# One ring of three PSUM banks for the attention stage, and queries and keys computed one period earlier

### What is the reference?

```python
def _L0_attn_ref(x, ln_g, ln_b, w_qkv, b_qkv, w_rel, w_out, b_out):
    b, t, dim = x.shape                     # 64, 82, 256
    hd, H = w_rel.shape                     # 16, 16
    ...
    xn = (x - mu) * jax.lax.rsqrt(var + LN_EPS) * ln_g + ln_b
    qkv = (xn @ w_qkv + b_qkv).reshape(b, t, 3, H, hd)
    ...
    scores = jnp.einsum('bhqd,bhkd->bhqk', q, k) * scale
    ...
    attn = jax.nn.softmax(scores + bias, axis=-1)
    out = jnp.einsum('bhqk,bhkd->bhqd', attn, v)
    out = jnp.transpose(out, (0, 2, 1, 3)).reshape(b, t, dim)
    return out @ w_out + b_out
```

### What does the change do?

The bank `psP` of the probability transposes goes, and `psQ` has three banks in place of two, so that the number of banks is the same. The transposes (`turn`) take their place in one ring with `xT`, `val`, `project` and `qk`; a use waits for the reader of the use three places before. Apart from that, product `j` of a quarter's queries and keys is issued one period earlier: the first one of quarter 1 ahead of the first period, and the last of each quarter in the third period of the four before, not the fourth. VectorE's reading (`read_qk`) moves with it.

```diff
@@ -663,15 +663,17 @@
         return [(a, 0, first)] + ([(0, first, size - first)] if first < size else [])
 
 
-    uses = [("xT", 0), ("xT", 1), ("xT", 2)] + [("qk", j) for j in range(4)] + [("val", 0), ("xT", 3), ("xT", 4), ("xT", 5)]
+    uses = [("xT", 0), ("xT", 1), ("xT", 2)] + [("qk", j) for j in range(4)] + [("val", 0), ("xT", 3), ("xT", 4), ("xT", 5), ("qk", 4)]
     for b in range(NB + 3):
-        uses += [("xT", n) for n in turned(b)]
+        earlier = [("turn", 4 * (b - 1) + g) for g in range(HG)] if 0 <= b - 1 < NB else []
+        uses += earlier[0:1] + [("xT", n) for n in turned(b)]
         uses += [("val", n) for n in valued(b)]
-        uses += [("project", n) for n in projected(b)]
-        if b // 4 + 1 < NQ:
-            uses.append(("qk", 4 * (b // 4 + 1) + b % 4))
+        uses += earlier[1:2] + [("project", n) for n in projected(b)] + earlier[2:3]
+        if (b + 1) // 4 + 1 < NQ:
+            uses.append(("qk", 4 * ((b + 1) // 4 + 1) + (b + 1) % 4))
+        uses += earlier[3:4]
     place = {use: k for k, use in enumerate(uses)}
-    by_act = {use: 1 + sum(u[0] != "qk" for u in uses[:k]) for k, use in enumerate(uses) if use[0] != "qk"}
+    by_act = {use: 1 + sum(u[0] not in ("qk", "turn") for u in uses[:k]) for k, use in enumerate(uses) if use[0] not in ("qk", "turn")}
     by_dve = {use: 1 + sum(u[0] == "qk" for u in uses[:k]) for k, use in enumerate(uses) if use[0] == "qk"}
 
     with ExitStack() as ctx:
@@ -700,13 +702,12 @@
         attT = sb("attT", [128, 2, RA]); rden = sb("rden", [T, NH, 1])
         po = sb("po", [128, 2, C])
         psS = ctx.enter_context(nc.psum_tensor("psS", [128, HG, 512], F32))
-        psP = ctx.enter_context(nc.psum_tensor("psP", [128, 512], F32))
-        psQ = ctx.enter_context(nc.psum_tensor("psQ", [128, 2, 512], F32))
+        psQ = ctx.enter_context(nc.psum_tensor("psQ", [128, 3, 512], F32))
         psO = ctx.enter_context(nc.psum_tensor("psO", [128, 512], F32))
         tokens = out.rearrange("b t c -> (b t) c")
 
         def bank(use):
-            return psQ[:, place[use] % 2, :]
+            return psQ[:, place[use] % 3, :]
 
         block = ctx.enter_context(nc.Block())
 
@@ -792,10 +793,12 @@
             def free(use):
 
                 k = place[use]
-                if k >= 2:
-                    before = uses[k - 2]
+                if k >= 3:
+                    before = uses[k - 3]
                     if before[0] == "qk":
                         te.wait_ge(S["psQ_dve"], by_dve[before])
+                    elif before[0] == "turn":
+                        te.wait_ge(S["probT_ready"], before[1] + 1)
                     else:
                         te.wait_ge(S["psQ_act"], by_act[before])
 
@@ -843,9 +846,9 @@
             def turn(b, g):
 
                 te.wait_ge(S["prob_ready"], 2 * b + g // 2 + 1)
-                te.wait_ge(S["probT_ready"], 4 * b + g)
+                free(("turn", 4 * b + g))
                 for s in range(4):
-                    mm = te.transpose(psP[0:T, s * T:s * T + T], prob[:, b % 2, g, s, :], ident_all[0:T, 0:T])
+                    mm = te.transpose(bank(("turn", 4 * b + g))[0:T, s * T:s * T + T], prob[:, b % 2, g, s, :], ident_all[0:T, 0:T])
                 mm.then_inc(S["turn_done"], 1)
 
             def weigh(b):
@@ -891,6 +894,7 @@
             val(0)
             for n in range(3, 6):
                 xT(n)
+            qk(1, 0)
             for b in range(NB + 3):
                 if b < NB:
                     scores(b)
@@ -910,8 +914,8 @@
                     project(n)
                 if 0 <= b - 1 < NB:
                     turn(b - 1, 2)
-                if b // 4 + 1 < NQ:
-                    qk(b // 4 + 1, b % 4)
+                if (b + 1) // 4 + 1 < NQ:
+                    qk((b + 1) // 4 + 1, (b + 1) % 4)
                 if 0 <= b - 1 < NB:
                     turn(b - 1, 3)
                 if 0 <= b - 2 < NB:
@@ -971,7 +975,7 @@
                 act.wait_ge(S["turn_done"], 4 * b + g + 1)
                 if g == 0 and b >= 2:
                     act.wait_ge(S["weigh_done"], b - 1)
-                act.activation(probT[:, b % 2, g, :, :].rearrange("p s t -> p (s t)"), psP[0:T, 0:4 * T],
+                act.activation(probT[:, b % 2, g, :, :].rearrange("p s t -> p (s t)"), bank(("turn", 4 * b + g))[0:T, 0:4 * T],
                                ACT.Copy).then_inc(S["probT_ready"], 1)
 
             for n in range(3):
@@ -1078,6 +1082,7 @@
             early = [n for n in range(NTL) if turn_at[n] - 2 < 0]
             for n in early[3:]:
                 normal_stats(n)
+            read_qk(1, 0)
             for b in range(NB + 3):
                 if b < NB:
                     shift(b, 0)
@@ -1087,8 +1092,8 @@
                 for n in turned(b + 2):
                     if n not in early:
                         normal_stats(n)
-                if b // 4 + 1 < NQ:
-                    read_qk(b // 4 + 1, b % 4)
+                if (b + 1) // 4 + 1 < NQ:
+                    read_qk((b + 1) // 4 + 1, (b + 1) % 4)
 
 
 def expert_block(nc, S, I, R, W, H, ident_all, out):
```

### What did one profiled run look like?

How to read it: one execution, slowest core, us unless ns; L and a number is a source line. 1 busy time by engine, 2 the same in 40 slices (tenths; PEclk the granted TensorE clock), 3 DMA queues, 4 the chain that set the end, 5 groups by cost and what they waited for, 6 DMA issues and landing times. The chain is left out here.

```text
span 857.2 us, 21559 instructions
## 1 busy us (share of the span) xinstructions
PE 682.6 (80%) x8354; PEld 535.9 (63%) x8354; DVE 551.1 (64%) x1189; ACT 388.2 (45%) x903; POOL 287.3 (34%) x361
## 2 busy tenths in 40 slices
PE   1879696461559999999999999999987589999960
PEld 1657543320347787777778777877775468888840
DVE  0627657843357887887787887887773246666625
ACT  1211111000035666665666666666664335555533
POOL 2475200001172433333323433331000455666333
PEclk9979899675568999999999999999997769999985
DMA  8990100005920111111111111111110422223127
GB/s 155 220 325 2 37 1 0 1 12 172 301 57 26 39 40 42 43 48 41 30 49 40 38 39 50 46 39 39 43 45 22 98 61 72 76 75 82 45 80 258
DMA packets 40784, 61.96 MB, mean 72 GB/s; under 512 B 9804, under 2 KB 27052, under 8 KB 40556
## 3 DMA queue, kind: packets, MB, share of 16 engines
q1 hardware_dynamic: 35532, 50.30, 20.8%
q0 software_dynamic: 5152, 10.29, 4.2%
HBM read 36.89 MB, written 18.00 MB: 64 GB/s over the span
## 5 line engine op out<-in xcount | busy, mean ns | idle before, releaser
L848 PE MATMUL psP<-ident_all,prob 82*82 82x82 f32 x1024 | 120.0, 240 | 21.5 <-ACT probT L974 21.5
L974 ACT ACTIVATE probT<-psP 82x328 f32<-82x328 f32 x256 | 112.7, 440 | 42.8 <-PE psP L848 42.7
L848 PEld LDWEIGHTS psP<-ident_all,prob 82*82 82x82 f32 x1024 | 90.4, 122 | 61.0 <-issue 38.4
L1037 DVE TENSOR_REDUCE mx<-psS 82x8 f32<-82x656 f32 x128 | 106.5, 832 | 34.3 <-PE psS L839 34.3
L769 POOL TENSOR_TENSOR h_flat<-h_flat,po 128x256 f32<-128x256 f32 x41 | 29.8, 727 | 259.3 <-ACT po L961 259.3
L1039 DVE TENSOR_TENSOR prob<-psS,mx 82x656 f32<-82x656 f32 x128 | 107.1, 837 | 4.4
L966 ACT ACTIVATE prob<-prob 82x656 f32<-82x656 f32 x128 | 94.3, 737 | 0.0
L816 PE MATMUL psQ<-hT,early 128*128 128x328 f32 (+10 forms) x336 | 90.0, 404 | 0.5 <-ACT hT L929 0.5
L944 ACT ACTIVATE oT<-psO 128x328 f32<-128x328 f32 x64 | 28.4, 444 | 76.6 <-PE psO L860 76.6
L816 PEld LDWEIGHTS psQ<-hT,early 128*128 128x128 f32 x336 | 55.5, 198 | 11.5 <-issue 3.0
L839 PE MATMUL psS<-kT,qT 32*82 32x82 f32 x2048 | 54.2, 243 | 10.4 <-DVE kT L1025 10.4
(11 more groups left out here) (222 smaller groups left out, 1288.5 us busy)
## 6 DMA issues: line engine op xcount, KB each, us to landing
img<-in_x SPq DMA_DIRECT2D x6, 1008.0 KB, 20.1
out<-h_flat SPq DMA_DIRECT2D x41, 128.0 KB, 2.8
fused_rows<-in_txt SPq DMA_DIRECT2D x1, 4928.0 KB
vv<-vs SPq DMA_DIRECT2D x24, 164.0 KB
h_flat<-entry_rows SPq DMA_DIRECT2D x6, 512.0 KB, 7.0
h_flat<-fused_rows SPq DMA_DIRECT2D x1, 2176.0 KB, 17.7
ex_w2a<-in_ff_w_A SPq DMA_DIRECT2D x1, 2048.0 KB, 13.8
ex_w1b<-in_ff_w_B SPq DMA_DIRECT2D x2, 1024.0 KB, 18.2
```

The costliest lines, as they stand in the source:

```text
L848: mm = te.transpose(psP[0:T, s * T:s * T + T], prob[:, b % 2, g, s, :], ident_all[0:T, 0:T])
L974: act.activation(probT[:, b % 2, g, :, :].rearrange("p s t -> p (s t)"), psP[0:T, 0:4 * T], ACT.Copy).then_inc(S["probT_ready"], 1)
L1037: v.tensor_reduce(mx[:, half, :, :], s4, X, ALU.max).then_inc(S["max_ready"], 1)
```

### What were the times without the change?

| | |
|---|---|
| Time, median of 3 runs | 854.73 us |
| Profiled execution, its own time | 858.98 us |
| Its span | 857.2 us |
| TensorE busy (matmuls) | 682.6 us, 80% |
| VectorE busy | 551.1 us, 64% |
| ScalarE busy | 388.2 us, 45% |
| GpSimd busy | 287.3 us, 34% |

### What was predicted before the run?

The prediction took TensorE to bound the attention stage and set the end. Removed waits of 21.5 and 10.4 us made 31.9; less a fifth, 25.5 us came off 854.7, giving 829 us, range 820 to 841.

### What happened to the run time?

New time over old: 0.9491, so faster.

The changed kernel took 811.64 us (median of 10 runs, 808.7 to 813.43) and the kernel before 854.48 us (median of 10, 852.79 to 858.7). The ratio is 0.9491, 95% interval 0.947 to 0.9511: faster by 42.8 us. The forecast was 829 us with a range of 820 to 841.

The account below looks back on a forecast made before the run.

Parts of the forecast that it names:

- a deduction of 6.4 us: Attention stage: a fifth off the 31.9 us, leaving 25.5, because VectorE becomes the limit in periods with few extra products.
- 21.5 us of idle time before the transposes: Attention stage: four transposes per period share one PSUM bank, each waiting for ScalarE's previous copy; 21.5 us over the run.
- 10.4 before the scores: Attention stage, every fourth period: scores wait for keys VectorE has just written; 10.4 us, removed by computing them earlier.
- The forecast's opposite case: Attention stage: ScalarE frees shared banks late, adding 0.5 us per period; 855 to 862 us; slower by over 1%: 0.02.
- The picture of the forecast: Attention periods with few extra products: VectorE, about 83% busy, becomes the limit and TensorE waits for its divided attention output.
- the sum: Attention stage: idle time shown before transposes and scores, 21.5 and 10.4 us, together 31.9 us in front of TensorE.

### Why was the prediction right in direction and too small in size?

**What the gain is made of.** The change took away TensorE's waits for PSUM readers in the attention stage, which TensorE bounds. With the old wait of each transpose for the copy of the one before put back on the three banks, the kernel took 836.95 us against 811.64: 25.3 us, the main cause. With queries and keys put back to their old period alone it took 822.8 us: 11.2 us. These make 36.5 of 42.8 us.

The forecast said 25.5 us. The 17.3 us that it lacked are a deduction of 6.4 us that should hardly have been made, 36.5 - 31.9 = 4.6 us by which it priced the waits too low, and 6.3 us in the first part of the stage that it did not have.

**Right: which waits go, and that little comes in their place.** The forecast removed 21.5 us of idle time before the transposes and 10.4 before the scores. The profile after has 0.1 and 0.7. The forecast's opposite case, a bank freed late by ScalarE behind an exponential, costing 0.5 us in every period, does not appear: from 440 to 480 us TensorE is busy for 40.00 of 40 us.

**Wrong: a fifth was taken off because VectorE would take over as the limit.** This is the step that failed with the largest single amount, 6.4 us. From 440 to 480 us VectorE's busy time rose from 32.50 to 36.03 us, but between 300 and 600 us it still waited 28.6 us for TensorE, and TensorE waited for its division only once, for 0.4 us. The picture of the forecast, TensorE waiting for the attention output in periods with few extra products, holds for the last periods alone. In the three periods before the last scores 3.28 us of shown waits went and the periods became only 1.3 us shorter, so 2.0 us did not come back there, not 6.4. Without the deduction the sum would have said 854.7 - 31.9 = 823 us.

**Wrong: the sum took a wait to cost the idle time in its row.** The rows gave 31.9 us; the two waits put back one at a time cost 25.3 + 11.2 = 36.5 us. With the shortest waits alone put back, at the third transpose of each period, the row showed 4.9 us of idle time and the kernel lost 8.0. Where TensorE was the limit all along, periods that held one wait of 0.18, 0.40 or 0.62 us became shorter by 0.36, 0.57 and 0.72 us, and the waits of the scores cost 0.06 us each more than shown. The end of a matmul is drawn after the moment at which the next could have gone, so the first part of a wait hides under a bar, and short waits are understated most. The Trainium skill, Perfetto Trace Analysis, section "Tensor Engine Instruction (MATMUL, LD_WEIGHTS)", says that the end time of a TensorE instruction is estimated by the profiler, not observed; these runs agree, with the numbers above. The idle time before the weight loads of the transposes errs the other way: it grew by 10.2 us where the kernel lost 8.0, and by 61.3 - 28.2 = 33.1 us where it lost 25.3. Before those of the scores it grew by 11.1 us for the 11.2.

**Not foreseen: the first part of the stage.** 42.8 - 36.5 = 6.3 us are left that neither single step back costs. The traces place them ahead of the scores of the sixth sample. From the stage's first product on TensorE to those scores the kernel before needed 55.3 us and the changed one 46.4, with the transposes' old wait put back 48.0, and with queries and keys put back 47.5. That is a gain of 8.9 us, of which the two steps cost 1.5 and 1.1.

About half of what is left, 3.0 us, lies ahead of the first period. Up to the transposes of the fourth tile both kernels with two banks for these products took 15.4 us, and all four with three banks 12.4. There the third tile's transposes no longer wait until the first one's are copied, and the 16 matmuls of the first queries and keys behind them went faster (before, then changed):

```profile
228.22 7.29 PE L816 MATMUL psQ<-hT,early 128*128 128x328 f32 x16 [0.47 <-ACT hT L929]
227.05 4.68 PE L819 MATMUL psQ<-hT,early 128*128 128x328 f32 x16 [0.47 <-ACT hT L933]
```

From 228 to 232 us the granted clock was 0.50, the 1.2 GHz level, in the kernel before and 1.00 in the changed one. The other half lies in the first periods. The kernel before, by stretch (length; busy PE, PEld, DVE, ACT, POOL; granted clock; DMA share; GB/s):

```profile
254.00:260.00 6.00, 5.38 (x58) 3.93 (x60) 2.64 (x6) 2.69 (x6) 2.76 (x5) 0.50 0.03 11
260.00:266.00 6.00, 5.82 (x106) 4.70 (x102) 4.76 (x9) 3.89 (x9) 0.00 (x0) 0.96 0.15 46
...
272.00:278.00 6.00, 5.38 (x77) 4.38 (x70) 4.43 (x8) 2.39 (x6) 1.35 (x3) 0.72 0.09 27
```

And the changed kernel:

```profile
254.00:260.00 6.00, 5.85 (x122) 4.97 (x126) 5.58 (x10) 3.89 (x10) 2.41 (x3) 1.00 0.16 48
260.00:266.00 6.00, 6.00 (x116) 5.00 (x107) 5.74 (x11) 4.17 (x11) 1.57 (x3) 1.00 0.09 20
...
272.00:278.00 6.00, 6.00 (x100) 5.07 (x99) 5.33 (x10) 4.43 (x12) 0.73 (x1) 1.00 0.22 61
```

The kernel before had its clock at 0.50 from 254 to 260 us, after a gap of 1.50 us before `xT` and one of 0.62 us before a transpose, and it fell once more around 275 us, after gaps of 0.69 and 0.62 us. The changed kernel ran at 1.00, the 2.4 GHz level, from 248 to 600 us. One more drop, in the period that starts at 401.3 us, cost the kernel before 7.76 - 6.11 = 1.65 us against the same period with only queries and keys moved. The profiled execution of the kernel before was its slowest (858.98 us, median 854.48), so some of these drops may be missing from a typical one. With queries and keys moved alone the kernel took 836.66 us, some 7 us less than the waits of the scores explain; its trace shows 3.6 us of that in the same first part (51.0 us in place of 55.3, less one wait of the scores) and the 1.65 us of the drop at 401.3 us. That fewer gaps kept the clock up fits all of this, but no run here set the clock apart from the gaps; how the 6.3 us divide between them stays open.

With the cost per wait found here, without the fifth taken off and without the first part of the stage, the forecast's sum would have been 854.5 - 36.5 = 818 us.

### What carries over to other kernels?

When TensorE is the limit, count its waits as well as adding up their idle time. Where it was the limit both before and after, the idle time shown before matmuls was the least that a wait cost in these runs, the growth before weight loads was as much or more, and waits of 0.2 us were worth about twice what the row says. Where another wait took over, in the last periods, the gain was less than shown. A ring of banks over all short-lived products can replace a bank of its own for one of them at no extra PSUM, as long as the reader of the use that had the bank before is done by then. Before taking something off for an engine that is to take over as the limit, compare its idle time with the gain in the same stretch, kind of period by kind of period. Here VectorE had 52.4 us of idle time where 13.1 + 8.3 = 21.4 us were to be gained, and TensorE came to wait for the attention output only in the last periods, which have the fewest products.

### What did the runs show of the hardware that was not expected?

Six traces of different executions mostly agree on the length of a given period in the steady part to 0.01 to 0.02 us, where its waits are the same, so a period is a finer measure than the whole time, whose runs spread by 3 to 6 us. Waits of 0.2 to 0.7 us in most periods did not lower the granted clock in the steady part: it was 1.00 from 420 to 600 us in the kernel before, with TensorE shown busy for 167.79 of 180 us. The drops do not follow from the size of the gaps alone. Around 254 us a gap of 1.50 us came first. But gaps of 0.69 us before the scores and 0.62 us before the second transpose stood ahead of the drops around 275 and 404 us, and the same pair, at 453.15 and 455.71 us, had a clock of 1.00 behind it.
